# Norm and moment scratch moved into PSUM, a third bank for second scores, moved places in a state-space loop

## What was changed

The square roots of the norms go from an SBUF tile into PSUM bank 7, and the moments of the back part from an SBUF tile into PSUM bank 7 (in the loop and the last unit) or bank 0 (after it). The second scores rotate over banks 3, 4 and 6 in place of 3 and 4, and the turned maxima move from bank 6 to bank 5. The first unit's product slots and sum places are new, and so are several places in the loop's lists; the input of B and C waits for the layer norm's result. Several `keep_busy` counts grow, some are new, and one shrinks.

```diff
-PE_Z, PE_X, PE_V, PE_BC, PE_U, PE_C = 3, 5, 7, 8, 10, 15
-DVE_VAR, DVE_NORM, DVE_Y, DVE_BC, DVE_BCN, DVE_DU = 3, 4, 6, 8, 9, 10
-POOL_SKIP = 15
+PE_Z, PE_X, PE_V, PE_BC, PE_U, PE_C = 3, 6, 6, 8, 11, 15
+DVE_VAR, DVE_NORM, DVE_Y, DVE_BC, DVE_DU, DVE_BCN = 3, 4, 6, 8, 11, 11
+POOL_SKIP = 11
+RESCORE = (3, 4, 6)
...
-FIRST_PROD = (0, 1, 2, 4, 3, 6, 7, 5, 2, 3, 0, 1, 7, 0, 6, 7)
+FIRST_PROD = (2, 0, 6, 4, 3, 1, 7, 5, 2, 3, 6, 7, 0, 1, 6, 7)
-FIRST_SUM_AT = (8, 9, 10, 15)
+FIRST_SUM_AT = (7, 8, 9, 13)
...
-SUM_AT = (6, 7, 7, 11, 13)
-LATE_AT = (1, 2, 3)
+SUM_AT = (3, 6, 7, 11, 15)
+LATE_AT = (-1, 3, 3)
...
-        nrm = sb("nrm", [P, TB * 2])
...
+        z_moments = lambda n: ps[:, n, 64:64 + 2 * HB].rearrange("p (b k) -> p b k", k=2)
+        nrm_bank = ps[:, 7, 128:128 + TB * 2]
...
-                        mm = eng.matmul(ps[BIAS:BIAS + 2, 6, tb * P:(tb + 1) * P],
+                        mm = eng.matmul(ps[BIAS:BIAS + 2, 5, tb * P:(tb + 1) * P],
...
-                    if u >= 2:
-                        eng.wait_ge(exped.sem, exped.count(at, u - 1))
+                    if u >= 3:
+                        eng.wait_ge(exped.sem, exped.count(at, u - 2))
...
-                    mm = eng.matmul(bank(3 + u % 2), k[:, kb * P:(kb + 1) * P], q,
+                    mm = eng.matmul(bank(RESCORE[u % 3]), k[:, kb * P:(kb + 1) * P], q,
...
-                keep_busy(9, 0)
+                keep_busy(4, 0)
                 turn_head(0)
-                keep_busy(12, 0)
+                keep_busy(20, 0)
...
             def mixture(at, coming=None):
-                keep_busy(16, 1)
+                keep_busy(24, 1)
                 turn_norm(at, n_moe, blocks(4))
+                keep_busy(5, 1)
...
-                keep_busy(4, 1)
+                keep_busy(8, 1)
                 turn_norm(at, n_ssm, blocks(4))
+                keep_busy(5, 1)
...
                 for p, (m, j) in enumerate(FIRST):
+                    if p == 2:
+                        eng.wait_ge(c_copied.sem, c_copied.count(at, 1))
+                        keep_busy(12, 3)
...
-                    elif p == 2:
-                        eng.wait_ge(c_copied.sem, c_copied.count(at, 1))
                     scan_input(at, m, j, FIRST_BANK[p])
                     if p == 2:
-                        keep_busy(8, 3)
+                        keep_busy(4, 3)
...
-            def front_x(at, hf, kf):
-
-                eng.wait_ge(c_copied.sem, c_copied.count(at, kf))
+            def front_xbc(at, hf, kf):
+
+                eng.wait_ge(znmr.sem, znmr.count(at, kf + 1))
                 for tb in range(HB):
                     eng.matmul(ps[:, 7, tb * 32:(tb + 1) * 32], ident[:], x_bc[:, hf * HB + tb, :],
                                start=(tb == 0), stop=False)
+
+            def front_x(at, hf, kf):
+
+                eng.wait_ge(c_copied.sem, c_copied.count(at, kf))
...
                 back_z(at, 1, 1)
-                keep_busy(16, 1)
+                keep_busy(22, 1)
                 back_v(at, 1, 1)
-                keep_busy(4, 1)
+                keep_busy(8, 1)
...
-                eng.activation(nrm[:, 0:HB * 2], ss[:, 0:HB * 2], ACT.Sqrt).then_inc(nrm_done.sem, nrm_done.up(at))
+                eng.activation(nrm_bank[:, 0:HB * 2], ss[:, 0:HB * 2], ACT.Sqrt).then_inc(nrm_done.sem, nrm_done.up(at))
...
-                eng.activation(std[:, 0:HB], meanvar[:, 0:HB, 1], ACT.Sqrt, bias=eps[:]
+                eng.activation(std[:, 0:HB], z_moments(bank)[:, :, 1], ACT.Sqrt, bias=eps[:]
...
-                    ins = eng.bn_aggr(meanvar[:, tb, :], stats[:, tb, :])
+                    ins = eng.bn_aggr(to[:, tb, :], stats[:, tb, :])
...
-                eng.tensor_scalar(rn[:, 0:nb * 2], nrm[:, 0:nb * 2], EPS, None, ALU.max
+                eng.tensor_scalar(rn[:, 0:nb * 2], nrm_bank[:, 0:nb * 2], EPS, None, ALU.max
...
-                moments(at, half5, zvar, HB)
+                moments(at, half5, zvar, HB, to=z_moments(bank))
...
-                    out=nmr[:, 0:HB], in0=meanvar[:, 0:HB, 0], scalar=-1.0, in1=rstd[:, 0:HB],
+                    out=nmr[:, 0:HB], in0=z_moments(bank)[:, :, 0], scalar=-1.0, in1=rstd[:, 0:HB],
...
+                        if p == DVE_DU:
+                            front_du(at, other, kf)
                         if p == DVE_BCN:
                             front_norm(at, other, kf)
-                        if p == DVE_DU:
-                            front_du(at, other, kf)
```

More of the change, by code:

```diff
@@ L810, in scan_unit, with sums, late_sums @@
                 other = 1 - hf
+                def sums(p):
+                    for j in range(NB - LAG):
+                        if p == SUM_AT[j]:
+                            sum_states(at, ks, j)
+                def late_sums(p):
+                    for k in range(LAG):
+                        if p == LATE_AT[k]:
+                            sum_states(at, ks - 1, NB - LAG + k)
+                late_sums(-1)
                 for p in range(NP):
@@ L816, in scan_unit @@
                     scan_input(at, p // QP, p % QP, RING[p % 4])
-                    for k in range(LAG):
-                        if p == LATE_AT[k]:
-                            sum_states(at, ks - 1, NB - LAG + k)
+                    late_sums(p)
                     if p == PE_Z:
@@ L822, in scan_unit @@
                         back_z(at, other, kb)
+                    if p != PE_U:
+                        sums(p)
                     if p == PE_X and kf is not None:
+                        front_xbc(at, other, kf)
                         front_x(at, other, kf)
@@ L826, in scan_unit @@
                         back_v(at, other, kb)
-                    for j in range(NB - LAG):
-                        if p == SUM_AT[j]:
-                            sum_states(at, ks, j)
                     if p == PE_BC and kf is not None:
@@ L833, in scan_unit @@
                         front_u(at, other, kf)
+                    if p == PE_U:
+                        sums(p)
                     if kf is None and p == 10:
@@ L952, in copy_max @@
                     eng.wait_ge(max_turned.sem, max_turned.count(at, h + 1))
-                    eng.activation(heads[BIAS:BIAS + 2, h % QUAD, 0], ps[BIAS:BIAS + 2, 6, :],
+                    eng.activation(heads[BIAS:BIAS + 2, h % QUAD, 0], ps[BIAS:BIAS + 2, 5, :],
                                    ACT.Copy).then_inc(max_copied.sem, max_copied.up(at))
@@ L960, in exp @@
                         eng.wait_ge(weighed.sem, weighed.count(at, h - HG + kb + 1))
-                    eng.activation(probsT[:, h % HG, kb, :], bank(3 + (TB * h + kb) % 2), ACT.Exp,
+                    eng.activation(probsT[:, h % HG, kb, :], bank(RESCORE[(TB * h + kb) % 3]), ACT.Exp,
                                    scale=SCALE).then_inc(exped.sem, exped.up(at))
@@ L1034, in ssm_inputs @@
                 eng.wait_ge(ss_done.sem, ss_done.count(at, 1))
-                eng.activation(nrm[:], ss[:], ACT.Sqrt).then_inc(nrm_done.sem, nrm_done.up(at))
+                eng.activation(nrm_bank, ss[:], ACT.Sqrt).then_inc(nrm_done.sem, nrm_done.up(at))
                 eng.activation(exp_one[:], one[:], ACT.Exp)
@@ L1100, in back_keep, with back_root @@
                 ins.then_inc(ytmp_done.sem, ytmp_done.up(at))
-            def back_root(at, hf, kb):
+            def back_root(at, hf, kb, bank):
                 eng.wait_ge(zvar.sem, zvar.count(at, kb + 1))
-                eng.activation(std[:, 0:HB], meanvar[:, 0:HB, 1], ACT.Sqrt, bias=eps[:]
+                eng.activation(std[:, 0:HB], z_moments(bank)[:, :, 1], ACT.Sqrt, bias=eps[:]
                     ).then_inc(zstd.sem, zstd.up(at))
@@ L1130, in scan_unit @@
                     back_keep(at, other, kb)
-                back_root(at, other, kb)
+                back_root(at, other, kb, 7)
                 eng.wait_ge(b_done.sem, b_done.count(at, NP * (ks - 1) + 3 * QP))
@@ L1182, in _ @@
                 back_sum(at, 1, 1)
-                back_root(at, 1, 1)
+                back_root(at, 1, 1, 0)
                 back_v(at, 1, 1)
@@ L1197, in _, with moments @@
             holds = []
-            def moments(at, src, done, nb=TB, vchain=vchain):
+            def moments(at, src, done, nb=TB, vchain=vchain, to=meanvar):
                 for tb in range(nb):
@@ L1321, in copy_max @@
                     eng.wait_ge(max_turned.sem, max_turned.count(at, h + 1))
-                    eng.tensor_copy(heads[BIAS:BIAS + 2, h % QUAD, 0], ps[BIAS:BIAS + 2, 6, :]
+                    eng.tensor_copy(heads[BIAS:BIAS + 2, h % QUAD, 0], ps[BIAS:BIAS + 2, 5, :]
                                     ).then_inc(max_copied.sem, max_copied.up(at))
@@ L1535, in front_du, with back_var, back_norm @@
                                                  ALU.mult).then_inc(du_done.sem, du_done.up(at))
-            def back_var(at, hf, kb):
+            def back_var(at, hf, kb, bank):
                 eng.wait_ge(z_done.sem, z_done.count(at, kb + 1))
```

(12 more changed lines are left out.)

## What the kernel has to compute

```python
def fp_step(y_prev):
    x_tilde = (x - y_prev) @ W_mix.T + y_prev
    bc = _shift1(y_prev) @ W_bc.T
    Bt = bc_normalize(B0 + bc[..., :D_STATE])   # v / max(norm(v), 1e-5)
    Ct = bc_normalize(C0 + bc[..., D_STATE:])
    y = _selective_scan(x_tilde, delta, A, Bt, Ct, D)
    return layer_norm(y)
y_star = fori_loop(0, 8, lambda i, y: y + 0.99 * (fp_step(y) - y), zeros)
y = fp_step(y_star)
z2 = z + _shift1(y) @ W_zy.T
return silu(z2) * y @ W_out.T
...
x = x + attention(layernorm(x))      # 16 heads of 8
x = x + mixture(layernorm(x))        # 8 experts of 256, top 2
x = x + state_space(layernorm(x))    # 256 channels, 16 states, above
x = x + mixture(layernorm(x))
```

## Baseline

| what | value |
|---|---|
| median of three runs | 10494.05 us |
| profiled execution | 10469.8 us |
| its span | 10467.9 us |
| TensorE busy | 9416.5 us (90%) |
| VectorE busy | 9001.1 us (86%) |
| ScalarE busy | 7323.1 us (70%) |
| GpSimd busy | 6115.6 us (58%) |
| GpSimd's wait for the first unit's scans | 3685.0 us in all |

### One profiled run, no edit

One profiled execution on the slowest core, in us unless ns is written; L12 is line 12 of the kernel. 1 busy time (PEld: TensorE's weight loads), 2 busy tenths in 40 slices (PEclk: granted clock), 3 DMA queues, 4 the chain that ended last, 5 costly groups with the idle time before them and its releaser, 6 DMA issues.

```text
span 10467.9 us, 258046 instructions
## 1 busy us (share of the span) xinstructions
PE 9416.5 (90%) x87978; PEld 6345.4 (61%) x87978; DVE 9001.1 (86%) x16781; ACT 7323.1 (70%) x15068; POOL 6115.6 (58%) x4900
## 2 busy tenths in 40 slices
PE   7989989899898998989989899898998989989898
PEld 4656656566565665656656566565665656656566
DVE  6978979789797897978979799797997979879798
ACT  5867768677686776867768576685766858668586
POOL 1936729367293672937729277392763927639286
PEclk9999999999999999999999999999999999999999
DMA  0000000000000000000000000000000000000000
GB/s 21 1 3 1 2 3 0 3 1 1 3 0 3 1 2 3 0 3 1 2 3 0 3 1 2 3 0 3 1 2 3 0 3 1 2 2 0 3 1 3
DMA packets 648479, 23.66 MB, mean 2 GB/s; under 512 B 629186, under 2 KB 647251, under 8 KB 647507
## 3 DMA queue, kind: packets, MB, share of 16 engines
q1 hardware_dynamic: 647890, 16.11, 3.7%
HBM read 9.40 MB, written 4.19 MB: 1 GB/s over the span
## 4 chain that ended last, share of the span: by engine, by line
DVE 34%; PE 24%; issue 18%; POOL 15%; ACT 5%; DVEq 2%; DMA 2%; POOLq 1%; SPq 0%; ACTq 0%
DVE work L1579 17%; POOL work L1678 14%; DVE work L1569 6%; PE ps L592 4%; PE ps L587 4%; PE ps L602 4%; PE ps L532 3%; PE ps L520 2%; DMA hend<-work 2%; ACT da L961 1%; PE ps L802 1%; DVE scan_in L1483 1%; DVEq L1563 1%; DVE stats L1201 1%; PE ps L497 1%
## 5 line engine op out<-in xcount | busy, mean ns | idle before, releaser
L1678 POOL TENSOR_TENSOR work<-work,crep 128x512 f32<-128x512 f32 x4608 | 5773.1, 1279 | 4275.5 <-DVE work L1518 3685.0
L1077 ACT ACTIVATE scan_in<-du,bcn 128x256 f32<-128x256 f32 x8832 | 3685.3, 497 | 22.8 <-PE ps L802 18.5
L1579 DVE TENSOR_TENSOR_SCAN work<-da,hend,ps 128x256 f32<-128x256 f32 x4608 | 3035.8, 723 | 41.8 <-PE ps L802 29.2
L802 PE MATMUL ps<-w_ident,scan_in 128*128 128x128 f32 x18432 | 2721.1, 282 | 324.8 <-ACT scan_in L1077 103.8
L802 PEld LDWEIGHTS ps<-w_ident,scan_in 128*128 128x128 f32 x18432 | 2028.2, 142 | 1284.0 <-issue 750.8
L1569 DVE TENSOR_TENSOR_SCAN work<-da,ps 128x512 f32<-128x512 f32 x2048 | 2362.4, 1199 | 15.4
L792 PE MATMUL ps<-work,w_sel 128*32 128x256 f32 x17792 | 1404.0, 392 | 154.8 <-POOL work L1678 143.4
L995 ACT ACTIVATE work<-ps,w_gate_b 128x512 f32<-128x512 f32 x512 | 351.9, 687 | 881.1 <-PE ps L587 865.7
L1308 DVE TENSOR_REDUCE smax<-ps 128x1 f32<-128x512 f32 x1024 | 660.8, 685 | 207.3 <-PE ps L497 203.3
L792 PEld LDWEIGHTS ps<-work,w_sel 128*32 128x32 f32 x17792 | 356.0, 108 | 613.7 <-POOL work L1678 360.5
L961 ACT ACTIVATE da<-ps 128x512 f32<-128x512 f32 x1024 | 573.9, 596 | 166.8 <-PE ps L520 159.5
(11 more groups left out here) (203 smaller groups left out, 12464.9 us busy)
## 6 DMA issues: line engine op xcount, KB each, us to landing
hend<-work SPq DMA_DIRECT2D x2304, 1.0 KB, 1.8
x_in<-in_x SPq DMA_DIRECT2D x17, 256.0 KB, 2.8
out<-work SPq DMA_DIRECT2D x16, 256.0 KB
gate_w<-in_gate_w SPq DMA_DIRECT2D x1, 1024.0 KB, 5.1
up_w<-in_up_w SPq DMA_DIRECT2D x1, 1024.0 KB, 7.2
down_w<-in_down_w SPq DMA_DIRECT2D x1, 1024.0 KB, 9.2
w_w_zy<-in_w_zy SPq DMA_DIRECT2D x1, 256.0 KB
work<-in_w_mix SPq DMA_DIRECT2D x1, 256.0 KB
```

The lines of the kernel that those rows point to most:

```text
L802: mm = eng.transpose(ps[:, bank, c:c + P], scan_in[:, m, tb, 2 * j + s].rearrange("p k c -> p (k c)"), ident[:])
L1077: ins = eng.activation(scan_in[:, m, tb, :, k, :], du[:, hf, tb, :].rearrange("p (e c) -> p e c", c=GC), ACT.Copy, scale=bcn[:, hf, tb, 0, ...
L1579: ins = eng.tensor_tensor_scan(hst[:, p % NHID, half], da[:, 1, 2 * p + s, :], ps[:, RING[p % 4], half], hend[:, 2 * p + s:2 * p + s + 1], ...
L1678: eng.tensor_tensor(prod[:, to, :].rearrange("p (s t) -> p s t", s=2), hst[:, p % NHID, :].rearrange("p (s t) -> p s t", s=2), crep[:, hf, ...
```

## A guess before measuring

VectorE was taken to set the loop's pace; gains of about 120 us in the loop, 7 in the last unit, 40 in attention, 30 in the first unit and 25 from the clock, together about 220 us, gave 10272 us, range 10190 to 10380.

## On the chip

The kernel now needs 1.6% less time.

The changed kernel takes 10328.2 us (median of four runs, 10318.81 to 10330.53) against 10491.28 us before: a ratio of 0.9842 with a 95% interval of 0.983 to 0.9854, or 163 us less. The profiled execution took 10330.53 us with a span of 10328.1 us.

The account below looks back on a forecast made before the run.

Parts of the forecast that it names:

- 120 us in the loop (127 with the last unit): Loop: shorter VectorE steps save about 0.95 us in each of 128 turns, about 120 us; the last unit adds 7 us.
- Why a two-column product took 682 ns: Loop, VectorE's mean-reciprocal product: excess is a wait for GpSimd's running product; a PSUM source avoids it, saving 2 x 0.48 us.
- That all of VectorE's saving lies on the path: Loop: VectorE, busy 46.09 of 46.5 us, sets the pace, so about 0.95 us a turn comes off the path.
- That the moved places of the loop give or cost at most 0.3 us a turn: Loop: du and norms after scan 11, skip after product 11, cost or give at most 0.3 us a turn.
- The way to the slower side: Unit starts: late fills cost VectorE about 1 us at 256 starts, transposes outlast waits; about 10580 us; slower chance 0.05.
- The third bank, 40 us: Attention, second scores: a third bank gives back about 2.5 of TensorE's 6.5 us wait a sequence, 40 us in all.
- The first unit, 30 us: First unit: products wait 2.1 us a sequence for state sums; new places remove most, 30 us in all.
- The transposes, 25 us: After the loop, clock 0.95: more transposes in the waits may give 1 to 2 us a sequence, 25 us.

## Review

### Why the prediction was right, and where its sum was not

The prediction said 10272 us, with 10190 to 10380 as its range, from four gains: 120 us in the loop (127 with the last unit), 40 in attention, 30 in the first unit, 25 from the clock. The kernel took 10328.2 us. The direction and the two large causes were right, the size too large by 56 us. By stages, between the two profiled executions, the loop gave 72 us of its 120 and the first unit lost 14 us in place of gaining 30; attention gave 43 us, and mixture, inputs and output together 34.

**The main cause** of the 163 us is the PSUM scratch in the loop. With it alone, on the kernel before, the time fell by 0.84% (0.61 to 1.06), some 88 us; with it taken back out of the changed kernel the time rose by 219 us to 10546.77. The third bank for the second scores gave 46 us alone, the added transposes 42 us (10370.18 us without them).

**Why a two-column product took 682 ns: right.** The prediction took the excess for a wait against GpSimd's running product. The trace of the kernel before shows it: of 288 of these products 16 fall where GpSimd is idle, and these take 160 to 163 ns; the other 272 end, in the median, 16 ns behind the end of a GpSimd product. The view of the line in the kernel before, and then after (minimum, median and maximum in ns):

```profile
L1545 DVE SCALAR_TENSOR_TENSOR nmr<-meanvar,rstd x288: 160/794/2049, 234.8 to 10396.7; 128x2 f32<-128x2 f32 x144
```

```profile
L1567 DVE SCALAR_TENSOR_TENSOR nmr<-ps,rstd x288: 158/159/161, 231.9 to 10258.9; 128x2 f32<-128x2 f32 x144
```

With one source in PSUM the same step takes 158 to 161 ns, GpSimd running or not: with the scratch alone, in the old order, 270 of the 288 begin inside a GpSimd product and none takes more than 161 ns. In the changed order this step would not have needed it, for there GpSimd is idle, or has just begun, when the step comes: with both sources back in SBUF it took 160 to 163 ns, and the max of the norms (952 and 1233 ns) took the wait in its place. The Trainium skill, "SBUF — State Buffer", section "SBUF: two separate sides", states that VectorE's instructions with two SBUF inputs (against a GpSimd instruction that reads SBUF, as these products do) or in a two-port mode and GpSimd's share a port pair under an exclusive lock, held for the whole instruction; by that rule, the trace agrees, with 160 ns free and up to 2049 ns blocked.

**That all of VectorE's saving lies on the path: the step that failed.** The prediction put 0.95 us a turn on the path, as VectorE was busy 46.09 of 46.5 us. VectorE's busy time fell by 0.88 us, close to that, and the turn by 0.41 us (46.53 to 46.12). An engine that is 99% busy has no wait in sight, but another chain may end just ahead of it. In the unit of the first half the product became 0.64 us shorter and the unit 0.56 (22.21 to 21.65 us). In the unit of the second half the product became 0.38 us shorter and the unit no shorter (24.32 to 24.47 us): there ScalarE (a table load of 1.28 us, root, four fills of 1.69 us, scaling of 1.00 us) and TensorE's turn of the norm result ended only 0.13 us ahead of the new y even before, and the load starts when ScalarE's earlier work ends, not when the product does. With the shorter product VectorE came early and waited 0.23 us ahead of the new y. Two runs show that this chain held the turn: with the new y and TensorE's turn one step later the wait was gone, the second half's unit took 24.13 us, the turn 45.77 us and the time was 10285.21 us, 43 us less than the changed kernel; with the scaling put ahead of the four fills the wait ahead of y was gone too, though the late fills then cost more elsewhere (10540.36 us). About 0.25 us a turn more went into gaps of 0.06 to 0.13 us ahead of three scans that now follow a shortened or moved small step; they stand in the turn of 45.77 us too, and what makes them is open.

The loop as a whole gave more than its turns suggest, as the first turn of each loop fell by 1.9 us (47.78 to 45.89). The scratch alone brought it to 46.75 us, and with the loop's old places under the scratch it was 46.63, so some 0.7 us of it belongs to the new places. What held the first turn before is open.

**That the moved places of the loop give or cost at most 0.3 us a turn: right.** With the old places put back on the changed kernel it took 10334.64 us, a ratio of 0.9845 beside 0.9842; the first turn's 0.7 us is 0.1 us a turn. The way to the slower side, a late fill at each unit start, did not happen. Its price, 10580 us, does not follow from its words: 256 waits of 1 us are twice the 127 us of the scratch, so the loop would lose by them and not give nothing.

**The third bank, 40 us: right.** TensorE's idle time ahead of the second scores fell from 6.5 to 3.8 us a sequence, and attention by 2.7 us; the bank alone gave 46 us.

**The first unit, 30 us: did not come.** GpSimd's wait there for the state sums went (2.0 us a sequence to nothing), but the stage from its first scan to the loop grew from 23.5 to 24.8 us (here and below means over fifteen sequences). The prediction counted a wait that did not set the stage's end: that end is VectorE's wait for TensorE's input ahead of the loop's first scan, and it grew from 2.1 to 3.0 us. The granted clock of the stage was not lower than before (0.92 against 0.89). The scratch alone leaves the stage at 23.6 us and the bank alone at 23.3; the changed kernel with the loop's old places has 24.7, with the old transpose counts 25.9. What is left are the first unit's own new slots and sum places, at about 2 us a sequence, of which the transposes give back 1.1. That is by exclusion, as these places were not run by themselves; scratch, bank and transposes by themselves add to 176 us against the 163 measured, which agrees in sign.

**The transposes, 25 us: too small.** They gave 42 us: 0.3 us a sequence in the mixture, 1.3 in the inputs, 0.9 in the first unit. In the sequence read, with the old counts, the granted clock of the first unit was 0.87 against 0.93 and of the mixture 0.95 against 0.99, where 1.00 is 2.4 GHz throughout and less means a part of the stretch at 1.2 GHz. In the inputs the mean was the same, 0.92, but the stretch at 1.2 GHz moved: with the old counts it lies around the inputs' start, in the changed kernel 11 to 13 us into them, and the three of its fifteen sequences that have one at the start too take 21.2 to 21.5 us there against 20.3 in the others.

### What to carry to other kernels

A step of a few columns that takes many times its idle-time duration can be a wait and not work: look whether it ends with another engine's instruction, and move one of its sources to a memory where it does not wait. Before the saving is counted, follow every chain from the step to the next meeting of the engines, unit by unit, for on a busy engine a second chain can be hidden with no slack at all, and the saving lasts only when its waiters are moved as well. Where such a wait depends on the phase of two engines, a new order can make an old small step the costly one, so judge the scratch and the order together.

### What the runs showed of the hardware

VectorE's blocked step needs no large operand: a max over four columns (eight in the first unit), with one tensor source in SBUF, took 158 ns at least and 350 ns at most in the kernel before, and 952 and 1233 ns in a turn where it was moved to a place at which GpSimd had begun a product 0.06 to 0.36 us earlier. From PSUM, at that place, it took 152 ns in the median beside a running product. The Trainium skill, "VectorE: DVE Perf Modes", section "Why PSUM operands drop a tier", states that a PSUM operand rules out the mode that takes both SBUF ports; the 152 ns beside a running product agree with that.

A blocked step can wait for more than one product: four of the 288 products of mean and reciprocal in the kernel before took 1787 to 2049 ns; they began inside one GpSimd product of 1286 ns and ended 14 to 22 ns behind the end of the next.

Writing the aggregates to PSUM cost 6 ns each (170 against 164 ns).
